# Expert results summed into h by accumulating DMAs, pads scattered in one block, column register read amid the gate matmuls

**Trace summary.** One profiled execution on the slowest core, in us unless ns is written; L12 is line 12 of the kernel. 1 busy time (PEld: TensorE's weight loads), 2 busy tenths in 40 slices (PEclk: granted clock), 3 DMA queues, 4 the chain that ended last, 5 costly groups with the idle time before them and its releaser, 6 DMA issues.

```text
span 1502.5 us, 36940 instructions
## 1 busy us (share of the span) xinstructions
PE 1366.8 (91%) x10980; PEld 1147.5 (76%) x10980; DVE 1121.1 (75%) x4766; ACT 939.3 (63%) x3292; POOL 503.7 (34%) x672
## 2 busy tenths in 40 slices
PE   3899999999999999996999999998599999999882
PEld 2788888888888888874888888887478888887651
DVE  2799999999999999994777777776255555556773
ACT  1788889889888988885555555453244444444331
POOL 3222233322223332211355444544243333333331
PEclk9799999999999999997999999999699999999996
DMA  1000000000000000000011111111233333336976
GB/s 52 21 21 21 25 25 25 25 20 22 21 25 25 25 25 21 21 14 8 34 66 58 53 51 51 59 48 58 72 108 94 99 95 94 98 97 195 282 225 217
DMA packets 56335, 97.45 MB, mean 65 GB/s; under 512 B 10160, under 2 KB 41040, under 8 KB 56016
## 3 DMA queue, kind: packets, MB, share of 16 engines
q1 hardware_dynamic: 37776, 49.40, 11.4%
q0 software_dynamic: 18368, 45.70, 9.0%
HBM read 49.91 MB, written 45.15 MB: 63 GB/s over the span
## 4 chain that ended last, share of the span: by engine, by line
PE 41%; DMA 7%; DVE 2%; issue 2%; ACT 1%; POOL 1%; SPq 0%; ACTq 0%; POOLq 0%; DVEq 0%
PE gate_ps L1150 11%; PE gate_ps L1094 6%; PE out_ps L1106 6%; PE up_ps L1094 6%; DMA expert_results<-silu,xs 6%; PE out_ps L1170 5%; PE misc_ps L1060 1%; PE up_ps L1159 1%; DMA stage<-expert_results 1%; PE misc_ps L1053 1%; PE aux_ps L1140 1%; PE misc_ps L1140 1%; PE aux_ps L1076 1%; POOL expert_rows L965 0%; DVE h L1448 0%
## 5 line engine op out<-in xcount | busy, mean ns | idle before, releaser
L660 ACT ACTIVATE probs<-probs,neg_max 128x128 f32<-128x128 f32 x1024 | 396.5, 391 | 23.6 <-DVE recip L485 15.2
L477 DVE CUSTOM_DVE_ANT_0 probs<-scores_ps,mask 128x128 f32<-128x128 f32 x1024 | 228.1, 281 | 11.0 <-issue 11.0
L995 POOL DMA_INDIRECT expert_results<-silu,xs x134 | 133.0, 993 | 274.3 <-ACT silu L1561 264.8
L1150 PE MATMUL gate_ps<-ffn_hi,xT 128*128 x536 | 205.5, 424 | 12.0 <-issue 6.5
L660 ACT ACTIVATION_READ_ACCUMULATOR probs<-probs,neg_max 128x1 f32 x1024 | 194.4, 190 | 0.0
L345 PE MATMUL turn_ps<-ident,probs 128*128 128x128 f32 x1024 | 150.3, 280 | 9.6 <-ACT probs L660 7.2
L229 POOL TENSOR_TENSOR rstd<-var_eps,minus_half 128x2 f32<-128x2 f32 x32 | 23.4, 731 | 402.4 <-DVE var_eps L534 402.4
L1551 ACT ACTIVATE silu<-gate_ps 128x256 f32<-128x256 f32 x134 | 51.5, 384 | 153.9 <-PE gate_ps L1150 153.8
L1150 PEld LDWEIGHTS gate_ps<-ffn_hi,xT 128*128 128x128 f32 x536 | 101.7, 190 | 56.6 <-issue 35.9
L1431 DVE TENSOR_TENSOR hid<-gate_ps,silu 128x256 f32<-128x256 f32 x134 | 56.8, 424 | 116.7 <-ACT silu L1551 116.5
L965 POOL DMA_INDIRECT expert_rows<-stage,slot_int x128 | 128.9, 1007 | 38.7 <-issue 29.3
(11 more groups left out here) (197 smaller groups left out, 3570.2 us busy)
## 6 DMA issues: line engine op xcount, KB each, us to landing
xs<-expert_rows SPq DMA_DIRECT2D x134, 132.0 KB, 2.1
stage<-expert_results SPq DMA_DIRECT2D x11, 1024.0 KB, 6.5
out<-h SPq DMA_DIRECT2D x16, 512.0 KB, 7.6
xT<-expert_results SPq DMA_DIRECT2D x5, 1024.0 KB, 6.2
piece<-in_ffn_w SPq DMA_DIRECT2D x32, 144.0 KB
expert_results<-silu,xs POOLq DMA_INDIRECT x134, 2.6
expert_rows<-stage,slot_int POOLq DMA_INDIRECT x128, 2.4
probs<-in_attn_w SPq DMA_DIRECT2D x1, 1024.0 KB, 5.5
```

Of the source, the lines that this page charges most:

```text
L477: last = nc.vector.tensor_tensor_reduce(probs[:, 4 * g + j, :], scores_ps[g][:, j * P:(j + 1) * P], mask[:], 1.0, NEVER, ALU.add, ALU.min, ...
L660: last = nc.scalar.activation(probs[:, j, :], probs[:, j, :], ACT.Exp, bias=neg_max[:, j:j + 1], scale=-1.0, accum_out=sums[:, j:j + 1])
L995: nc.gpsimd.indirect_dma_start(out=results_d, out_offset=at, in_=silu[:, t % 2, D:2 * D], in_offset=None).then_inc(result_in[t % 2], 16)
L1150: mm = nc.tensor.matmul(gate_ps[t % 2][:].rearrange("p (w n) -> p w n", w=2), xT[:, 0, a, k, at:at + P], both_w[b][:, :, k, bass.ds(column ...
```

**Old kernel.**

| what | value |
|---|---|
| median of 3 runs | 1503.82 us (1501.92 to 1509.25) |
| time of the profiled execution | 1504.31 us |
| its span | 1502.5 us |
| PE, DVE, ACT, POOL busy | 91%, 75%, 63%, 34% of the span |
| mean granted TensorE clock | 0.97 of full speed |
| scatters of expert results, line 995 | 134, each 993 ns of GpSimd |
| loads of expert tiles | 134 of 132 KB, 2.1 us to landing |
| fetches of results | 16 of 1024 KB, 6.5 us and 6.2 us to landing |
| stores of h | 16 of 512 KB, 7.6 us to landing |

**Reference program.**

```python
h = W[x] + 2.0 * (A[x] @ B)
h = h + attention(layernorm(h))                      # 16 heads of 16, causal
xf = layernorm(h).reshape(S, 256)                    # S = 8192 tokens
shared = silu(xf @ sg.T) * (xf @ su.T) @ sd.T        # hidden 512
scores = sigmoid(xf @ router_w.T)                    # 16 experts in 4 groups
# the best 2 of 4 groups by (scores + bias), the best 4 experts in them, weights normed
routed = sum over the token's 4 experts of w * (silu(xf @ gate_w[e]) * (xf @ up_w[e])) @ down_w[e]
h = h + shared + routed
```

**Change tried.** The fetches to buffers and VectorE's adds are gone. In their place GpSimd's queue issues, for each group and each of its two result rows, a DMA of 512 KB from DRAM that accumulates into h; the second for a group waits until the first has landed. For the first 12 groups one is issued behind the result scatter of each tile from 106 on; for the last 4, all first halves and then all second halves, when all results have landed. The four pads of the first part are scattered together in iteration 13 of the group loop, ahead of the rows of group 12; before, one each in iterations 13 to 16, behind the rows. TensorE reads the weight column of tile t+1 into a register within the gate matmuls of tile t; before, ahead of the matmuls of the tile itself.

```diff
-    back_in = [sem(f"back_in{k}") for k in range(3)]
-    back_added, stored = sem("back_added"), sem("stored")
+    back_in = [sem(f"back_in{b}") for b in range(4)]
+    stored = sem("stored")
...
-        def fetch(g):
-            need(sp, back_added, 2 * (g - BUFS) + 2)
-            sp.dma_start(back_rows(g), results[:, g]).then_inc(back_in[g % BUFS], 16)
-
         def store(g):
-            sp.wait_ge(back_added, 2 * g + 2)
+            sp.wait_ge(back_in[g % 4], 32 * (g // 4 + 1))
             sp.dma_start(out_rows[:, GT * g:GT * g + GT, :], h[:, GT * g:GT * g + GT, :]).then_inc(stored, 16)
...
             if g < GROUPS - 1:
                 root(g + 1)
+            if g == A_GROUPS + 1:
+                for x in range(EG):
+                    scatter_pad(0, x)
             if g > 0:
                 scatter(g - 1, 0)
                 scatter(g - 1, 1)
             if g < DUMMIES:
                 lay_dummy(g)
-            if A_GROUPS < g <= A_GROUPS + EG:
-                scatter_pad(0, g - A_GROUPS - 1)
+        def add_back(g, k):
+            b = g % 4
+            if k:
+                pool.wait_ge(back_in[b], 32 * (g // 4) + 16)
+            nc.gpsimd.dma_start(h[:, GT * g:GT * g + GT, :].rearrange("p t d -> p (t d)"), results[:, g, k],
+                                accum_op=ALU.add).then_inc(back_in[b], 16)
+
         for t in range(ALL_TILES):
             scatter_result(t)
             if 3 <= t < 3 + EG:
                 scatter_pad(1, t - 3)
+            adds = t - ADD_TILE
+            if adds == 0:
+                for k in range(2):
+                    pool.wait_ge(result_in[k], 16 * ((TILES[0] + 1 - k) // 2))
+            if 0 <= adds < 2 * A_GROUPS:
+                add_back(adds // 2, adds % 2)
+        pool.wait_ge(shared_added, 2 * GROUPS)
+        for k in range(2):
+            pool.wait_ge(result_in[k], 16 * (ALL_TILES // 2))
+        for k in range(2):
+            for g in range(A_GROUPS, GROUPS):
+                add_back(g, k)
...
-        def gate_and_up(t, column):
+        def expert_column(t):
+            return pe.value_load(table[0:1, 1, t:t + 1], min_val=0, max_val=3 * D)
+
+        def gate_and_up(t, columns):
+            column = columns[t]
...
+                    if k == KC - 1 and n == 0 and t + 1 < ALL_TILES:
+                        if t + 1 == TILES[0]:
+                            pe.wait_ge(tabled, 2)
+                        columns[t + 1] = expert_column(t + 1)
...
-        def add_back(g):
-            dve.wait_ge(back_in[g % BUFS], 16 * (g // BUFS + 1))
-            at = h[:, GT * g:GT * g + GT, :].rearrange("p t d -> p (t d)")
-            for k in range(2):
-                if k:
-                    dve.wait_ge(back_added, 2 * g + 1)
-                tt(at, back_rows(g)[:, k, :], at, ALU.add).then_inc(back_added, 1)
```

More of the change, by code:

```diff
@@ L67 @@
 XS = 8
-BACK_TILE = 106
 BUFS = 3
@@ L883, in part @@
         return int(g >= A_GROUPS)
[L885 to L888, removed]
     @block.sync
@@ L920, in _ @@
             load(t)
-            g = (t - BACK_TILE) // 2
-            if (t - BACK_TILE) % 2 == 0 and 0 <= g < A_GROUPS:
-                if g == 0:
-                    for k in range(2):
-                        sp.wait_ge(result_in[k], 16 * ((TILES[0] + 1 - k) // 2))
-                fetch(g)
             if (t - STORE_TILE) % 2 == 0 and t >= STORE_TILE:
                 store((t - STORE_TILE) // 2)
[L929 to L935, removed]
+        for g in range((ALL_TILES - STORE_TILE + 1) // 2, A_GROUPS):
+            store(g)
         for g in range(A_GROUPS, GROUPS):
@@ L1187, in _ @@
         pe.wait_ge(shared_added, 2 * GROUPS)
-        columns = {}
+        columns = {0: expert_column(0)}
         for t in range(ALL_TILES):
[L1190 to L1193, removed]
+            gate_and_up(t, columns)
             if t == 0:
@@ L1475, in _ @@
                 tile_table(1)
-            if t >= ADD_TILE and (t - ADD_TILE) % 2 == 0 and (t - ADD_TILE) // 2 < A_GROUPS:
-                add_back((t - ADD_TILE) // 2)
         low_mid(ALL_TILES - 1)
-        for g in range(A_GROUPS, GROUPS):
-            add_back(g)
     @block.scalar
```

**Forecast.** The prediction took the expert stage to end the kernel, with TensorE busy for 103.87 of 105 us in its steady part. From 1503.8 us, less 17 and 12, plus 3, it summed to 1478 us; it forecast 1476 us, range 1450 to 1505.

**After the run.** Run time went down by 0.7%.

The changed kernel takes 1493.6 us (median of 6 runs, 1491.42 to 1497.35) against 1503.78 us for the kernel before, measured again beside it. The ratio is 0.993, with a 95% interval from 0.991 to 0.995: faster by about 10 us, where 28 us had been forecast (1476 us; the prediction's own sum gives 1478). The measured time lies inside the range of 1450 to 1505 us.

The account below looks back on a forecast made before the run.

Parts of the forecast that it names:

- Pads in one block: Start of the expert stage: no late pad gates tile 0's load, removing most of 19.90 us TensorE idle; 17 us off.
- Column register amid the matmuls: Steady expert tiles: most of the gate weight loads' idle hides, about 100 tiles times 0.12 us; 12 us off.
- Accumulating DMAs: Last tiles and tail: a small loss that cancels the spared adds; 3 us added altogether, with the widest doubt.
- the spared adds: VectorE's adds no longer needed: 9.80 us in the tail, of which only the last, about 2.5 us, is exposed.
- the third term: The accumulating DMAs in the last tiles and tail: 3 us added altogether, with the widest doubt.
- The way to slower: Last tiles and tail: accumulations at 8 us per 512 KB pace both, giving about 1585 us; slower by over 0.5%: 0.15.

**Why the kernel became faster by less than forecast.**

The main cause: the accumulating DMAs cost 26 us, and they took back most of what the other two parts gained, 35.7 us by the trace. The kernel became faster by 10 us where 28 had been forecast. Alone they made the kernel slower, from 1505.03 to 1531.47 us; without them the other two parts gave 1468.06 us; all together took 1493.6 us.

- **Pads in one block: right.** 17 us had been taken off for the idle before tile 0. The first result scatter came 18.8 us sooner: the idle of 19.90 us before the turning of tile 0 is gone, and 2.73 us before its gate are left.
- **Column register amid the matmuls: right, the size too small.** 12 us had been forecast, because the idle at the gate's first weight load (0.21 and 0.18 us) was thought not to be all recoverable: the split of the next middle tile looked only just early enough. Alone it gave 16.5 us, 0.16 us a tile over result scatters 0 to 98, from 2.83 to 2.67 us on average: most of the idle of about 0.2 us. The idle did not vanish from the weight loads; it stands now, 0.24 us long, before the first load of the result, behind a gate matmul that still runs, and TensorE's matmuls no longer wait for it. TensorE was then busy for 90 of 90 us from 1250 to 1340, so the split of the middle tile did not hold it there.
- **Accumulating DMAs: the wrong step.** The prediction said that the same bytes cross, that an accumulation also reads h, that result scatters queue behind 512 KB pieces, and that the loss would be small and offset by the spared adds: 3 us added altogether. It measured 26.9 us by the trace, 20.3 in the last 35 tiles and 6.6 in the tail. The read of h and the queue were named and then given no price. In the tail, where nothing else runs beside them, accumulations moved 208 GB/s on average; plain copies of the same size on the same queue, with the same waits, moved 373, and with them the whole kernel took 1465.08 us. An accumulation of 512 KB thus holds the DMA engines for about 2.5 us, 1.8 times as long as a copy with its 1.4 us, and GpSimd for 0.94 us at the issue instead of 0.57. Smaller pieces and 32 fewer vector operations bought nothing near that.
- **Why it showed so fully amid the tiles.** The DMA engines were 0.72 busy there before, and were 0.95 busy in the changed kernel while moving no more, 220 GB/s. The order of issue put each first half on the path: it landed 5.2 to 7.4 us after its issue began, and GpSimd stood idle for 4.7 us of that (56.0 us in 12 waits) with a finished result behind it, 9.07 us a pair of tiles against 7.2 before. With the second half issued three tiles after the first and the stores of h six loads later, the accumulations still being there, the kernel took 1476.34 us. So two statements hold together: with this order the accumulation costs 28.5 us over a plain copy, and with accumulations this order costs 17 us over a better one. The costs overlap and are not to be summed. The better order, two moves that were not run apart, still left the kernel 8 to 10 us behind the 1468.06 us of the fetches and VectorE's adds.
- **What was luck.** The two gains were 6.7 us larger than the 29 us taken off for them, and hid that much of a loss that was put at 3 us and measured 26.9. So the time missed the forecast of 1476 us by 18 us and not by 24, and its place inside the range says little for the third term.
- **The way to slower.** The accumulations were given a worst case of 8 us each, pacing the last tiles. They did pace the last tiles, but they landed after 5.2 to 7.4 us there, overlapped with each other, and held the engines for about 2.5 us each in the tail: the mechanism was real and its size about a third.

The Trainium skill ("DMA: Bandwidth & Descriptors", section "SDMA does more than copy") states that an addition in the DMA engine is an elementwise reduction of two streams. No rate stands beside it; the runs here show 208 against 373 GB/s, which would fit a second stream that has to be read, but no run shows that this is the reason.

**What to carry to other kernels.**

Price an accumulating DMA by the time that it holds the DMA engines, not by its bytes. Here it was 1.8 times a copy's, and replacing 2.5 us of exposed vector adds with it cost 26 us. Before an instruction that waits is put on a queue, ask what stands behind it there: a second half waiting for a first held finished results on GpSimd, and a store waiting for its sum held tile loads on SyncE, which made the kernel with the later second halves take 1512.42 us instead of 1476.34. A change of three parts wants three ledgers: the starts of one regular instruction, here the result scatter, set both gains and the loss apart from two traces alone, and the runs agreed within 1 to 2 us.

**What the hardware showed unexpectedly.**

- Plain copies of 512 KB from DRAM into on-chip memory moved 373 GB/s on average on GpSimd's queue, accumulating ones 208, each with nothing else running and the engines busy in nearly all of the time.
- DMA busy share and bytes can part: the last tiles moved 224 GB/s at a share of 0.72 before and 220 GB/s at 0.95 after.
- TensorE's granted clock had in that stretch a mean of 0.86 in the changed kernel, after 1.00 before, with TensorE busy for 80 of 108 us instead of 97 of 117. In the kernel with the later second halves TensorE stood idle for 9.89 us up to 1411.93; from there to 1416.6 the granted clock was 0.50 (1.2 GHz) and the six matmuls of a gate took 2.56 us, and from 1417.1 on it was 1.00 (2.4 GHz) and they took 1.42 us.
- An idle of TensorE's weight loads costs by its place. Some 0.2 us before the gate's first load cost about 0.16 us a tile; 0.24 us before the result's first load, behind a longer matmul, left TensorE busy for 90 of 90 us.
